# Moving weight splits, late statistics, a norm chain and the last batch's first norm in an attention and mixture-of-experts kernel

## The diff under test

Expert weights 2 and 3 are split in batch 2, and 4 to 7 in batches 3 to 6, so that batch 7 splits none. In batch 7 the last pair of column sums moves behind the step that writes zT. Statistics from the third pair on are taken one block later, the last four of them after the last block; the first chain (16 tiles) moves from blocks 36 and 37 to 38 and 39, and the norm of batch 0 from 38 to 39. The last batch's first norm moves from n = 3 to 4 and its fill from 4 to 5.

```diff
--- before.py
+++ after.py
@@ -54,9 +54,9 @@
 
 NEEDS = [max(EARLY + E, whole(4)) if g < 4 else whole(6) if g < 6 else whole(g + 1) for g in range(B)]
 FETCH = {30: 0, 31: 1, 33: 2, 34: 3, 37: 4, 38: 5}
-STAT_AT = {**{28 + q: (q,) for q in range(8)}, 37: (8,), 38: (9,), 39: (10,), 40: (11, 12, 13)}
-CHAIN_AT = {36: (0, 4, 0), 37: (0, 4, 1), 40: (4, 7, None)}
-NORM_AT = {38: 0}
+STAT_AT = {28: (0,), 29: (1,), **{29 + q: (q,) for q in range(2, 9)}, 39: (9,), 40: (10, 11, 12, 13)}
+CHAIN_AT = {38: (0, 4, 0), 39: (0, 4, 1), 40: (4, 7, None)}
+NORM_AT = {39: 0}
 PAIRED = 8
 RELAYED = CH // 2
 COPIES = 8
@@ -71,7 +71,7 @@
 ROW_SLOTS = 10
 KT_SLOTS = 4
 W_ROW = 2 * F + FC + D
-SPLIT_AT = {1: ((0, 2), (1, 5)), **{b: ((b, 3),) for b in range(2, B)}}
+SPLIT_AT = {1: ((0, 2), (1, 5)), 2: ((2, 2), (3, 5)), **{b: ((b + 1, 3),) for b in range(3, B - 1)}}
 W_SLOTS = 8
 
 
@@ -922,9 +922,10 @@
                 if n >= 1:
                     gelu(n - 1)
                 if n == 3:
-                    first_norm(B - 1)
                     exponents(B - 1)
                 if n == 4:
+                    first_norm(B - 1)
+                if n == 5:
                     fill(B - 1)
                 if n in NORM_AT:
                     last_norm(NORM_AT[n])
@@ -1216,7 +1217,7 @@
                         routers[B - 2].place()
                     if cur and c:
                         key_lo(c - 1)
-                    if cur and c % 2 and (c < CH // 2 or b == B - 1):
+                    if cur and c % 2 and (c < CH // 2 or b == B - 1 and c < CH - 1):
                         column_sums(c // 2)
                     if b == B - 1 and c % 2 == 0:
                         early_table(c // 2)
@@ -1251,8 +1252,8 @@
                     dve.wait_ge(o_pe, CH * b)
                     dve.scalar_tensor_tensor(zT[:, :], psO[:, :], bout_col[:, 0:1], xT_raw[:, p * S:(p + 1) * S],
                                              ALU.add, ALU.add).then_inc(zT_done, 1)
-                if b < B - 1:
-                    for i in range(CH // 4, CH // 2):
+                if cur:
+                    for i in range(CH // 4 if b < B - 1 else CH // 2 - 1, CH // 2):
                         column_sums(i)
                 if cur:
                     dve.wait_ge(ksum_done, CH // 2 * (b + 1))
```

## What the kernel has to compute

```python
x = x + attention(x)                      # per batch of 512 tokens, 8 batches, width 128
    q, k, v = split(x @ W_qkv)            # 16 heads of 64
    q, k = relu(q @ W_f + b_f), relu(k @ W_f + b_f)
    kv = einsum("bhnd,bhne->bhde", k, v)
    out = einsum("bhnd,bhde->bhne", q, kv) / (q . k.sum(tokens) + 1e-6)
    attention(x) = out @ W_out + b_out
x = layernorm(x)
    logits = x @ gate_w.T                 # 8 experts
    probs, idx = top_k(softmax(logits), 2)
    h = gelu(x @ w1[idx] + b1[idx])       # 512 wide
    ffn(x) = sum over the 2 experts of probs * (h @ w2[idx] + b2[idx])
x = layernorm(x + ffn(x))
```

## The kernel as it stood

| what | value |
|---|---|
| time, median of 3 | 445.69 us (445.41 to 446.4) |
| profiled execution | 445.93 us, span 444.1 us |
| busy: TensorE, VectorE, ScalarE, GpSimd | 416.7, 330.3, 275.4, 162.8 us |
| granted TensorE clock, mean | 0.983 of full speed |
| chain of waits by engine | TensorE 85%, VectorE 6%, transfers 3%, issue 3% |
| one batch's key stage, 209.90 to 223.30 us | VectorE busy 11.68 us, TensorE 13.40 us |
| one expert block in the steady stretch | 3.43 us |

### Its profile

One profiled execution on the slowest core, in us unless ns is written; L12 is line 12 of the kernel. 1 busy time (PEld: TensorE's weight loads), 2 busy tenths in 40 slices (PEclk: granted clock), 3 DMA queues, 4 the chain that ended last, 5 costly groups with the idle time before them and its releaser, 6 DMA issues.

```text
span 444.1 us, 8811 instructions
## 1 busy us (share of the span) xinstructions
PE 416.7 (94%) x2724; PEld 332.5 (75%) x2724; DVE 330.3 (74%) x953; ACT 275.4 (62%) x554; POOL 162.8 (37%) x165
## 2 busy tenths in 40 slices
PE   7899999999999999999999989999999999999930
PEld 6786676676676676676676556599999999999920
DVE  3585988979978978978978997776664334477783
ACT  4764667667667667667667647278555655556555
POOL 3011001431431431431431420266777656555540
PEclk9999999999999999999999999999999999999985
DMA  7990520600600510600500470798898998598443
GB/s 210 310 234 25 166 71 13 190 26 13 191 24 13 183 34 13 191 25 13 167 26 13 121 248 14 232 336 283 242 286 265 338 288 247 148 386 285 139 139 103
DMA packets 44549, 69.42 MB, mean 156 GB/s; under 512 B 6791, under 2 KB 27788, under 8 KB 44376
## 3 DMA queue, kind: packets, MB, share of 16 engines
q1 hardware_dynamic: 35528, 58.26, 42.6%
q0 software_dynamic: 4544, 8.54, 5.6%
q10 hardware_dynamic: 4432, 2.07, 1.6%
HBM read 51.89 MB, written 18.40 MB: 158 GB/s over the span
## 4 chain that ended last, share of the span: by engine, by line
PE 85%; DVE 6%; DMA 3%; issue 3%; ACT 1%; POOL 1%; ACTq 1%; POOLq 0%; SPq 0%; DVEq 0%
PE psO L608 11%; PE psA L500 10%; PE psA L501 10%; PE psA L502 10%; PE psG L738 9%; PE psA L587 5%; PE psS L738 5%; PE psG L500 4%; PE psA L655 3%; PE psG L630 3%; PE psG L501 3%; PE psG L502 3%; PE psG L599 2%; DMA cst<-consts 2%; PE psO L546 1%
## 5 line engine op out<-in xcount | busy, mean ns | idle before, releaser
L458 POOL DMA_INDIRECT expert_rows<-rows,pos x64 | 62.0, 968 | 95.0 <-PE psA L502 60.5
L483 POOL DMA_INDIRECT expert_results<-q_act,kT x56 | 55.6, 993 | 33.3 <-DVE q_act L1301 22.2
L763 ACT ACTIVATE kT<-psA,bf_col 128x512 f32<-128x512 f32 x64 | 44.0, 688 | 35.0 <-PE psA L502 34.7
L608 PE MATMUL psO<-qn,mixed 128*128 128x512 f32 x128 | 64.4, 594 | 0.0
L763 ACT ACTIVATE q_act<-psA,bf_col 128x512 f32<-128x512 f32 x64 | 44.1, 689 | 23.6 <-PE psA L502 23.1
L938 DVE TENSOR_TENSOR k_lo<-psA,k_hi 128x512 fp32r<-128x512 f32 x64 | 43.8, 686 | 17.4 <-ACT k_hi L763 16.8
L738 PE MATMUL psG<-x_raw,q_act 128*128 x384 | 46.9, 275 | 0.2
L738 PEld LDWEIGHTS psG<-x_raw,q_act 128*128 128x128 f32 x384 | 44.9, 192 | 0.6 <-issue 0.6
L587 PEld LDWEIGHTS psA<-cst,kT 128*128 128x128 f32 x256 | 31.2, 140 | 18.0 <-issue 5.6
L587 PE MATMUL psA<-cst,kT 128*128 128x128 f32 x256 | 38.6, 273 | 4.4 <-DVE k_lo L938 1.5
L763 ACT ACTIVATE k_hi<-psA 128x512 fp32r<-128x512 f32 x64 | 38.1, 595 | 7.5 <-PE psA L587 7.3
(11 more groups left out here) (219 smaller groups left out, 1054.0 us busy)
## 6 DMA issues: line engine op xcount, KB each, us to landing
k_hi<-expert_weights SPq DMA_DIRECT2D x15, 578.0 KB, 5.4
k_lo<-expert_weights SPq DMA_DIRECT2D x15, 578.0 KB, 5.1
w_more<-expert_weights SPq DMA_DIRECT2D x9, 578.0 KB, 5.8
expert_weights<-w_more SPq DMA_DIRECT2D x8, 512.0 KB, 2.9
kT<-expert_rows SPq DMA_DIRECT2D x28, 132.0 KB, 4.1
bc<-normalisers SPq DMA_DIRECT2D x14, 256.0 KB, 3.9
gm<-normalisers SPq DMA_DIRECT2D x14, 256.0 KB, 4.4
w_raw<-w SPq DMA_DIRECT2D x8, 256.0 KB, 3.4
```

The lines of the kernel that those rows point to most:

```text
L458: pool.indirect_dma_start(xs, bass.IndirectOffsetOnAxis(ap=pos_2[o % 2][:, j, k:k + 1], axis=0), rows_2[o % 2][:, j, k, :], None).then_inc ...
L483: pool.indirect_dma_start(ys, bass.IndirectOffsetOnAxis(ap=xrow[r][:, c, D:D + 1].bitcast(I32), axis=0), yrow[u][:, c, :], None, bounds_ch ...
L608: mm(psO[:, :], mixed[:, c, :], qn[:, c % 4, :], start=c == 0, stop=c == CH - 1).then_inc(o_pe, 1)
L763: return act.activation(out_, in_, func, **kw)
```

## Timing with the edit

Change in run time: +0.6%.

The changed kernel took 448.21 us (median of 11, 447.15 to 450.41) against 445.6 us before (median of 11): ratio 1.006, 95% interval 1.0042 to 1.0078, slower by about 2.6 us. The execution that was profiled took 447.32 us, near the fast end of the changed kernel's times.

| stretch | before, us | after, us | difference |
|---|---|---|---|
| start to batch 0's norm matmuls | 33.64 | 33.30 | -0.34, no part of the change; it lies between 32.5 and 34.5 us in the traces of all kernels here |
| from there to batch 7's mix matmuls | 242.47 | 241.87 | -0.60 |
| to the second layer of block 0 | 15.96 | 15.97 | 0 |
| second layer of block 0 to that of block 3 | 10.95 | 13.07 | +2.12 |
| second layer of block 3 to that of block 36 | 114.27 | 114.26 | 0 |

A forecast was written before the change was run, and what follows sets the result against it. The prediction took TensorE to bound nearly the whole kernel, with the change acting where other engines release it. It summed 445.7 - 0.6 + 1.7 + 2.0 = 448.8 us, range 446.6 to 450.4.

The forecast's parts named there:

- the attention part: Last attention batch: without its weight split, one VectorE subtraction of about 0.6 us leaves the chain; -0.6 us.
- the last batch's first norm: Expert blocks: first_norm behind block 3's GELUs ends near 302.9 us, TensorE's rank matmuls wait for it; +1.7 us.
- the late statistics: Kernel end: moved chain steps and one more statistics step end the second chain near 435.0, not 433.04 us; +2.0 us.
- they set the end: Kernel end: ScalarE's last four norms start as soon as the second chain ends and set the end; behind the +2.0 us.
- the last chain might hide at the end: Kernel end, strongest way to a faster kernel: the last chain fits in the wait for the last stores; with first_norm early, 444.5 us.
- The wait of 1.6 us for the fetch in block 28: Block 28: the fetch wait before its statistics stays, since those two early steps aren't moved; no term in the sum.

## Review

### Why the prediction of a slower kernel was right, and where a term was wrong

The forecast was 448.8 us: 445.7 us, less 0.6 for the attention part, plus 1.7 for the last batch's first norm, plus 2.0 for the late statistics. The kernel took 448.21 us, 2.6 us more than before. Put back or left alone one by one, the three came to -1.1, +2.9 and +0.7 us (444.56 against 445.67, 448.21 against 445.28, 445.28 against 444.56). The direction and nearly the size of the forecast came out, but the last term was far too large and the one before it too small. That the two errors covered each other was luck.

**The main cause: TensorE waits for the first norm.** The last batch's first norm was moved behind the GELUs of expert block 3, and TensorE's rank matmuls, which need it, stayed in their place. The forecast gave the gap as 1.7 us. The trace shows TensorE idle for 1.96 us until ScalarE's last norm tile, and the step from block 0 to block 3 2.12 us longer. With the norm moved back alone the kernel took 445.28 us, 2.9 us less; with the norm left there and only the rank matmuls moved one block later it took 445.45 us, 2.8 us less. So it is the order of the two that costs, and not ScalarE's work.

**Why the gap was 2.1 and not 1.7 us.** The forecast let the GELUs slide forward by the whole 1.5 us of the norm that no longer stood ahead of them. But the GELUs need the first layer's matmuls, and they can't slide ahead of those. In the trace the table load in front of the GELUs starts only after a wait of 0.36 us for these matmuls, though ScalarE was free, and the GELUs start behind the load. Counted from the second layer of block 0, the GELUs began 8.17 us on instead of 9.06: 0.9 us sooner, not 1.5. The load took 1.28 us. The Trainium skill ("ScalarE: Activation LUTs", What ACT_TABLE_LOAD costs) states about 1283 ns for the load itself; the trace agrees.

**What the forecast left out: the clock, as far as shown.** In the trace of the changed kernel the granted clock stayed at 1.00 behind the gap. In the trace of the same kernel with only the late statistics put back it was 0.55 over 303.60 to 306.90 us (nearly all of it at 1.2 GHz instead of 2.4), behind a gap of the same length (1.97 us), and the blocks lost another 1.56 us. That kernel, without the late statistics, took 448.26 us, and 3.7 us more than with the norm and the rank matmuls in order (444.56 us), where the trace has 2.1 us of gap and 1.6 of clock; but the trace is of its slowest execution, so that the sums agree is no proof. A clock that falls in some executions would explain why taking the gap away gave 2.8 to 2.9 us and not 2.1, and fits the wider spread of the times with the gap (447.15 to 450.41 us). The mean granted clocks of whole executions point the same way: 0.973 to 0.983 with the change, below 0.980 in most of its executions and 0.973 in the slowest, against 0.980 to 0.983 in all twelve with the norm put back. With only the rank matmuls moved it was below 0.980 in two of twelve, though, so a low mean alone doesn't show a fall behind the gap. In how many of the executions the clock fell behind the gap isn't shown, as only two with the gap were profiled and the mean also holds 15 to 20 us at 1.2 GHz at the end of every trace. The Trainium skill ("TensorE: Matmul & The Clock Gate", Part 1) says that the moment at which the clock changes varies from run to run of one kernel. The two traces here, of kernels that are alike up to the gap, fit this in that the clock fell in one and not in the other; one kernel profiled twice is not among the runs.

**The wrong step: "they set the end".** The forecast charged 2.0 us for the late statistics, on the ground that ScalarE's last four norms set the end. What it said of the engines was roughly so: from block 36 on these norms came 1.6 us later, where it had 2.0 (the last block's results came 0.3 us later, not 0.6). But they did not set the end. Before, every output had landed at 442.4 us, while GpSimd does one last add when the last fetch lands, from 434.75 to 435.47 us, and its closing drain ended 8.42 us behind that add, at 443.9 us. The span ended at 444.1 us, behind that drain. ScalarE thus had 1.5 us of slack, and the trace of the changed kernel grew by only 0.21 us behind block 36. The forecast did see that the last chain might hide at the end, in the wait for the last stores; it hid behind GpSimd's drain. In the times, putting the late statistics of the changed kernel back changed nothing (448.26 against 448.21 us); with the norm in its old place they cost 0.7 us (445.28 against 444.56). In the trace of that kernel the last output landed 1.0 us behind the drain. With the last add moved from GpSimd to VectorE, so that the drain ended at 435.9 us, the same statistics cost 1.9 us (445.0 against 443.07), close to the forecast. So the delay of the norms was rightly seen and what bounds the end was not.

**The first term held.** It said that batch 7 without its weight split is 0.6 us shorter. In the trace it was 0.60 us shorter, and nothing was lost up to the expert blocks; with the weight splits and the column sums changed alone the kernel took 444.56 us, 0.5 to 1.3 us under the kernel before. The wait of 1.6 us for the fetch in block 28, which the forecast said would stay, is there in both traces.

### What to carry to other kernels

When an operation moves on one engine, look on every other engine for the instruction that waits for it and whether that one moves too: here the place of one call on TensorE decided over 2.8 us. A gap on TensorE can cost more than its length: in one trace the clock fell behind it and 1.56 us more were lost. And the end of the span must be traced to the last closing instruction of every engine, and not to the last compute: here an engine that had almost nothing to do closed last, and hid 1.2 of the 1.9 us that a change cost.

### What the runs showed of the hardware

- GpSimd's closing drain ended 8.40 to 8.43 us behind the end of GpSimd's last operation in all eight traces, whether that was an add or an indirect store. Its recorded duration (9.18 us with the add, 10.37 without) differs because it is counted from before that operation. What it waits for is not shown. Here it set the end of the kernel before: moving the one add of 0.72 us to VectorE, which did it in 0.42 us, gave 1.2 to 1.5 us.
- Behind TensorE gaps of 1.96 and 1.97 us the granted clock stayed at 1.00 in one trace and fell to 1.2 GHz in the other.
